# Attention probabilities transposed by DMA in place of TensorE, and projections over four PSUM banks

## The edit

The probabilities of a batch, hi and lo halves and the 257th key, lie in one row buffer of 17 blocks of 128 columns (float16, 544 KB over 128 partitions), one buffer for each of the two batches. The SyncE queue transposes each buffer with one DMA transpose as soon as its low halves and last key are there; the 33 transposes of a step on TensorE and their copies on VectorE and ScalarE are gone. The last key's probabilities are now formed on GpSimd by three small operations a batch. The loads of the context, before in a loop of their own, are issued behind the transposes of a step. The PSUM banks BE and BF, where the transposes went, are given to the projections, which rotate over four banks. Attention of the second batch stands behind v_proj(0).

```diff
+P_BLOCKS = 2 * KC * LM // P + 1
...
-        proj_banks = (BA, BB)
+        proj_banks = (BA, BB, BE, BF)
...
-        p_all = xa.take([2, PAIRS, L + 1], F16)
-        p_hl = [p_all[:, n] for n in range(2)]
+        p_rows = [xa.take([P_BLOCKS * P], F16) for _ in range(PB)]
...
-        pT = xa.take([PB, 2, 2, KC, P], F16)
-        p_last = xa.take([P], F16)
-        pT_last = xa.take([P], F16)
+        pT = [xa.take([P_BLOCKS, P], F16) for _ in range(PB)]
+        p_last_f = xa.take([PAIRS], F32)
...
+            def p_transposed(m):
+
+                for b in range(PB):
+                    sp.wait_ge(s["p_lo"], m * 8 + (4 + 4 * b))
+                    sp.wait_ge(s["p_last_ready"], m * 2 + (1 + b))
+                    if m > 0:
+                        sp.wait_ge(s["pv_ps"], m * 2 - 1 + b)
+                    sp.dma_start_transpose(pT[b], p_rows[b]).then_inc(s[f"pt_landed{b}"], 16)
+
+            def load_ctx(st, par):
+
+                sp.wait_ge(s["split_lo"], st - 1)
+                sp.dma_start(ctx_stage[par], i["ctx_t"][st]).then_inc(s[f"ctx_landed{par}"], 16)
+
+            load_ctx(2, 0)
+            for m in range(STEPS):
+                p_transposed(m)
+                if m + 3 < STEPS:
+                    load_ctx(m + 3, (m + 1) % 2)
...
+            def last_keys(m, b):
+
+                js = slice(b * KC, b * KC + KC)
+                pool.wait_ge(s["recip_done"], m * 2 + (1 + b))
+                pool.sem_inc(s["pool_waits"], 1)
+                g.tensor_tensor(p_last_f[:, js], sm[:, js, LM], recip[:, js], ALU.mult).then_inc(s["last_f32"], 1)
+                pool.wait_ge(s["last_f32"], m * 2 + (1 + b))
+                pool.sem_inc(s["pool_waits"], 1)
+                both = p_last_f[:, js].unsqueeze(1).broadcast_to((P, 2, KC))
+                g.tensor_copy(p_last[b][:, :, 0, js], both).then_inc(s["last_f16"], 1)
+                pool.wait_ge(s["last_f16"], m * 2 + (1 + b))
+                pool.sem_inc(s["pool_waits"], 1)
+                g.tensor_tensor(p_last[b][:, :, 1, js], both, p_last[b][:, :, 0, js], ALU.subtract
+                                ).then_inc(s["p_last_ready"], 1)
...
                 def k_proj(c):
                     if cur:
-                        pe.wait_ge(s["proj_free"], from_zero(n0 + c - 1))
-                        split_product(proj_banks[c % 2][:], wk, ctx_hl[par],
+                        pe.wait_ge(s["proj_free"], from_zero(n0 + c - 3))
+                        split_product(proj_banks[c][:], wk, ctx_hl[par],
...
-                    pe.wait_ge(s["p_lo"], st * 8 - 4)
-                    p_transposes(0)
...
                 k_proj(2)
-                if prev:
-                    pe.wait_ge(s["p_last_ready"], st)
-                    pe.wait_ge(s["pv_free"], from_zero(st * 2 - 2))
-                    m.transpose(BH[:, 0:P // 2].bitcast(F16), p_last, ident16).then_inc(s["pt_ps"], 1)
-                    pe.wait_ge(s["pt_dve"], st * 3 - 2)
-                    pe.wait_ge(s["pt_act"], st * 2 - 1)
-                    p_transposes(1)
                 k_proj(3)
                 if prev:
                     pe.wait_ge(s["vl_ready"], st)
-                    for b in range(PB):
-                        pe.wait_ge(s["pt_dve"], st * 3 - 1 + b)
-                        pe.wait_ge(s["pt_act"], st * 2 - 1 + b)
-                        attention(b)
+                    pe.wait_ge(s["pv_free"], from_zero(st * 2 - 2))
+                    pe.wait_ge(s["pt_landed0"], st * 16)
+                    attention(0)
                 v_proj(0)
+                if prev:
+                    pe.wait_ge(s["pt_landed1"], st * 16)
+                    attention(1)
```

More of the change, by code:

```diff
@@ L175, in perceiver_block @@
         p_off = xa.at
-        p_all = xa.take([2, PAIRS, L + 1], F16)
-        p_hl = [p_all[:, n] for n in range(2)]
+        p_rows = [xa.take([P_BLOCKS * P], F16) for _ in range(PB)]
+        p_hl = [[z[:, n * KC * LM:(n + 1) * KC * LM].rearrange("p (c x) -> p c x", c=KC) for z in p_rows] for n in range(2)]
+        p_last = [z[:, 2 * KC * LM:2 * KC * LM + LAST_ROWS].rearrange("p (r n j) -> p r n j", r=2, n=2) for z in p_rows]
         pt_off = xa.at
-        pT = xa.take([PB, 2, 2, KC, P], F16)
-        p_last = xa.take([P], F16)
-        pT_last = xa.take([P], F16)
+        pT = [xa.take([P_BLOCKS, P], F16) for _ in range(PB)]
+        p_last_f = xa.take([PAIRS], F32)
         vl_all = xa.take([STEPS, P], F16, parts=LAST_ROWS)
@@ L262, in perceiver_block @@
         ctx_landed0 ctx_landed1 dft_landed idft_landed wt_landed0 wt_landed1 wt_landed2 ab_landed out_landed
-        vlast_stored vl_landed last_zero p_last_ready
+        vlast_stored vl_landed last_zero last_f32 last_f16 p_last_ready pt_landed0 pt_landed1
         ln_var ln_rstd ln_out tr_ps tr_hi tr_free w_hi w_lo bq_done q_ps q_f32 q_hi q_lo ctxl_split last_ps last_hi last_lo
         bias_ps bias_done x_biased proj_ps proj_hi proj_free split_hi split_lo s_ps s_free s_max s_neg exp_done
-        sums_sc recip_done p_hi p_lo q_ready vl_ready pt_ps pt_dve pt_act pv_ps pv_hi pv_free att_copied
+        sums_sc recip_done p_hi p_lo q_ready vl_ready pv_ps pv_hi pv_free att_copied
         wo_ps x1_done fold_ps fold_hi fold_free wt_sums ab_split abias_ps abias_done wt_hi wt_lo spec_ps spec_done
@@ L332, in _ @@
                              ).then_inc(s["vl_landed"], 16)
[L333 to L342, removed]
+            def p_transposed(m):
[13 more added lines that the diff above has]
+                    load_ctx(m + 3, (m + 1) % 2)
+                if m + 3 == STEPS:
+                    sp.wait_ge(s["split_lo"], STEPS)
+                    for n in range(2):
+                        sp.dma_start(dft[n], i["dft16"][n]).then_inc(s["dft_landed"], 16)
+                    sp.dma_start(idft, i["idft"]).then_inc(s["idft_landed"], 16)
             def load_piece(e, n, done):
@@ L400, in _ @@
             pool.wait_ge(s["bias_done"], 1)
-            g.memset(p_last, 0.0).then_inc(s["last_zero"], 1)
-            pool.wait_ge(s["last_zero"], 2)
+            for b in range(PB):
+                g.memset(p_rows[b][:, 2 * KC * LM:], 0.0).then_inc(s["last_zero"], 1)
+            pool.wait_ge(s["last_zero"], 3)
             def weight_sums(k):
@@ L420, in step @@
                                     ).then_inc(s["vl_ready"], 1)
[L421 to L426, removed]
+                    last_keys(st - 1, 1)
                 if cur:
@@ L444, in step @@
                     last.then_inc(s["att_copied"], 1)
+                if cur and prev:
+                    last_keys(st, 0)
             step(0, prev=False)
@@ L450, in _ @@
                             ).then_inc(s["x_biased"], 1)
+            last_keys(0, 0)
             weight_sums(0)
@@ L590, in k_hi @@
                         act.wait_ge(s["proj_ps"], n0 + c + 1)
-                        hi(kT[0][:, c, :, 0:LM], proj_banks[c % 2][:].rearrange("p (b x) -> p b x", b=PB),
+                        hi(kT[0][:, c, :, 0:LM], proj_banks[c][:].rearrange("p (b x) -> p b x", b=PB),
                            SK / (SX * SW)).then_inc(s["proj_hi"], 1)
@@ L599, in v_hi @@
                         act.wait_ge(s["proj_ps"], n0 + 5 + t)
-                        hi(v_hl[0][:, t, :], proj_banks[t % 2][:], 1.0 / SW).then_inc(s["proj_hi"], 1)
+                        hi(v_hl[0][:, t, :], proj_banks[t][:], 1.0 / SW).then_inc(s["proj_hi"], 1)
                     else:
@@ L614, in p_hi, with attention_hi @@
                     for j in range(b * KC, b * KC + KC):
[L615 to L621, removed]
+                        hi(p_hl[0][b][:, j - b * KC, :], sm[:, j, 0:LM], recip[:, j:j + 1]).then_inc(s["p_hi"], 1)
+                def attention_hi(b):
+                    act.wait_ge(s["pv_ps"], st * 2 - 1 + b)
+                    for r in range(HC):
+                        rows = slice(r * DK, (r + 1) * DK)
+                        last = hi(att_st[0][rows, :, b, :],
+                                  (BG, BH)[b][rows, :].rearrange("p (c x) -> p c x", c=KC)[:, :, r * S:(r + 1) * S],
+                                  1.0 / SP_)
+                    last.then_inc(s["pv_hi"], 1)
                 if prev:
@@ L628, in step @@
                 k_hi(1)
-                if prev:
-                    pt_copy(0)
                 if nxt:
@@ L634, in step @@
                 k_hi(2)
-                if prev:
-                    pt_copy(1)
                 k_hi(3)
@@ L641, in step @@
                     act.wait_ge(s["att_copied"], from_zero(st - 1))
-                    for b in range(PB):
[L643 to L649, removed]
+                    attention_hi(0)
                 v_hi(0)
+                if prev:
+                    attention_hi(1)
                 if mixing is not None:
@@ L877, in k_lo @@
                         dve.wait_ge(s["proj_hi"], n0 + c + 1)
-                        lo(kT[1][:, c, :, 0:LM], proj_banks[c % 2][:].rearrange("p (b x) -> p b x", b=PB),
```

(42 more changed lines are left out.)

## What the kernel has to compute

```python
def _L0_xattn_ref(query, key, value, mask, Wq, bq, Wk, bk, Wv, bv, Wo, bo):
    B, S, D, H = (2, 1024, 512, 16)
    ...
    K = key @ Wk.T + bk
    V = value @ Wv.T + bv
    ...
    scores = jnp.einsum('bhqd,bhkd->bhqk', Q, K) / jnp.sqrt(jnp.float32(DK))
    scores = jnp.where(mask == 0, -jnp.inf, scores)
    weights = jax.nn.softmax(scores, axis=-1)
    attn = jnp.einsum('bhqk,bhkd->bhqd', weights, V)
    attn = attn.transpose(0, 2, 1, 3).reshape(b, -1, D)
    return attn @ Wo.T + bo
...
x = x + _L0_xattn_ref(_layernorm(x, axis=-1), ctx_1024, ctx_1024, mask, ...)
x = x + _L0_attn_ref(_layernorm(x, axis=-1), ...)
x = x + _L0_ffn_ref(_layernorm(x, axis=-1), ...)
```

## The kernel as it stood

| | |
|---|---|
| time, median of 3 | 904.05 us (903.9 to 905.18) |
| span of the profiled execution | 903.8 us |
| TensorE matmul busy | 855.8 us (95%) |
| VectorE busy | 670.7 us (74%) |
| ScalarE busy | 525.5 us (58%) |
| GpSimd busy | 272.6 us (30%) |
| chain that ended last | TensorE 68%, VectorE 13%, ScalarE 10% |
| mean DMA rate | 119 GB/s |

### Profiler output for the unedited kernel

How to read it: one execution, slowest core, us unless ns; L and a number is a source line. 1 busy time by engine, 2 the same in 40 slices (tenths; PEclk the granted TensorE clock), 3 DMA queues, 4 the chain that set the end, 5 groups by cost and what they waited for, 6 DMA issues and landing times.

```text
span 903.8 us, 19602 instructions
## 1 busy us (share of the span) xinstructions
PE 855.8 (95%) x7696; PEld 590.1 (65%) x7696; DVE 670.7 (74%) x1117; ACT 525.5 (58%) x1008; POOL 272.6 (30%) x241
## 2 busy tenths in 40 slices
PE   5979999999999999999999999999499999999994
PEld 3535555555655556555555664455499999999994
DVE  6957867777677777777687856888887887789750
ACT  3526655765566655666566622425557788777850
POOL 1393344232442224331343100002112323442232
PEclk9989999999999999999999999999699999999998
DMA  9440111101110011101010040211389888998911
GB/s 347 161 140 1 47 49 47 38 8 46 46 46 11 36 46 46 46 0 46 1 47 1 2 186 1 94 47 46 82 319 345 312 328 320 330 342 304 336 51 39
DMA packets 22493, 107.15 MB, mean 119 GB/s; under 512 B 5055, under 2 KB 7679, under 8 KB 11184
## 3 DMA queue, kind: packets, MB, share of 16 engines
q1 hardware_dynamic: 19872, 99.52, 30.4%
q0 software_dynamic: 2576, 7.02, 2.2%
HBM read 100.17 MB, written 6.88 MB: 118 GB/s over the span
## 4 chain that ended last, share of the span: by engine, by line
PE 68%; DVE 13%; ACT 10%; issue 6%; DMA 1%; SPq 1%; POOL 1%; ACTq 0%; DVEq 0%; POOLq 0%
PE bank L1263 52%; PE bank L1597 10%; ACT arena L531 5%; DVE arena L769 4%; DVE arena L902 3%; PE bank L1365 3%; ACT arena L608 3%; DVE arena L896 2%; ACT arena L729 1%; DMA arena<-l_dram,arena 1%; DMA arena<-in_mask 1%; DVE arena L904 1%; PE bank L1559 1%; DVE arena L784 0%; PE bank L1570 0%
## 5 line engine op out<-in xcount | busy, mean ns | idle before, releaser
L1263 PE MATMUL bank<-arena 128*128 128x512 f16 (+7 forms) x5296 | 690.9, 291 | 13.4 <-issue 4.6
L1263 PEld LDWEIGHTS bank<-arena 128*128 128x128 f16 (+1 forms) x5296 | 425.7, 99 | 262.4 <-issue 10.6
L531 ACT ACTIVATE arena<-arena 128x257 f16<-128x257 f32 (+3 forms) x293 | 252.5, 907 | 13.0 <-DMA arena<-in_wq_t 7.5
L531 ACT ACTIVATE arena<-bank 128x512 f16<-128x512 f32 (+2 forms) x319 | 135.2, 428 | 190.7 <-PE bank L1263 130.4
L769 DVE SCALAR_TENSOR_TENSOR arena<-arena 128x2048 f16<-128x2048 f32 (+2 forms) x95 | 207.8, 2201 | 30.2 <-ACT arena L531 30.2
L769 DVE SCALAR_TENSOR_TENSOR arena<-bank,arena 128x512 f16<-128x512 f32 (+1 forms) x286 | 143.5, 506 | 101.6 <-ACT arena L531 97.0
L1597 PE MATMUL bank<-arena 128*128 128x160 f16 x1536 | 110.0, 233 | 0.6
L1597 PEld LDWEIGHTS bank<-arena 128*128 128x128 f16 x1536 | 106.1, 98 | 2.2 <-DVE arena L1199 1.8
L608 ACT ACTIVATE arena<-arena 128x257 f32<-128x257 f32 x128 | 63.5, 498 | 65.3 <-DVE arena L904 65.3
L481 POOL DMA_INDIRECT out<-arena x16 | 45.8, 2860 | 132.1 <-DVE arena L1194 129.7
L424 POOL COPY arena<-arena 128x32 f16<-128x32 f16 x16 | 3.8, 236 | 228.6 <-DVE arena L918 228.6
(11 more groups left out here) (100 smaller groups left out, 462.9 us busy)
## 6 DMA issues: line engine op xcount, KB each, us to landing
arena<-in_w SPq DMA_DIRECT2D x64, 1024.0 KB, 5.2
arena<-in_ctx_t SPq DMA_DIRECT2D x16, 1024.0 KB, 4.7
arena<-in_awt SPq DMA_DIRECT2D x3, 1024.0 KB, 6.8
l_dram<-arena SPq DMA_DIRECT2D x4, 512.0 KB, 3.7
x_dram<-arena SPq DMA_DIRECT2D x1, 2048.0 KB, 12.9
arena<-in_x_t SPq DMA_DIRECT2D x2, 512.0 KB, 4.3
arena<-in_wq_t SPq DMA_DIRECT2D x1, 1024.0 KB, 7.4
arena<-in_x_t SPq DMA_DIRECT2D x1, 1024.0 KB, 9.9
```

Source lines behind the costliest of these rows:

```text
L531: return a.activation(dst, src, ACT.Copy, scale=scale)
L1263: last = m.matmul(out_ap, w, x, start=(n == 0), stop=(n == len(pairs) - 1))
```

## Expected

The prediction took TensorE to bound the attention stage (28.48 us busy in a 28.60 us step). From 904 us it subtracted 30 for the transposes and 1 for the banks, giving 873 us, range 864 to 910.

## Timing with the edit

The kernel now needs 2.7% less time.

The change makes the kernel faster: 878.92 us (median of 8) beside 903.84 us for the kernel before on the same chip, a ratio of 0.9733 (95% interval 0.9718 to 0.9747). The spans of the profiled executions are 879.4 and 903.8 us. The executions of the changed kernel fall into two groups: 878.3 to 879.0 us with a mean granted clock of TensorE of 0.981 to 0.984, and 880.0 to 882.6 us with 0.977 or 0.978. The profiled one, at 881.23 us and 0.977, is of the second group.

What follows compares the result with a forecast made beforehand.

Steps and rivals of the forecast that it cites:

- main term: Attention stage, TensorE: 33 transposes out of each of 16 steps save 1.9 us a step, 30 us in all.
- The transfer is hidden: Attention steps: transposing 544 KB lands after 4 to 6 us; 6.5 us available for the first, 8 for the second, narrowly.
- The strongest rival: Attention steps: 8 us per transfer, the second 7 us late every step, about 985 us; "slower" was given 0.26.
- The banks: Projections in the attention stage: four banks free them from waiting for evictions; 0.12 us idle a step, 1 us in all.
- GpSimd's small new operations fit into its idle time: GpSimd in the attention steps: its small new operations find room in idle time; no cost was added for them.
- The sum: Whole kernel: 904 - 30 (transposes) - 1 (banks) = 873 us.

## Afterwards

### Why the prediction was right, and where its terms were off

**The main cause.** TensorE bounded the attention stage (28.48 us busy in a step of 28.60), and the change took 33 transposes of 128 x 128 out of each of its 16 steps. With the DMA transposing kept and 33 useless transposes put back on TensorE the kernel took 901.3 us beside 878.9, and the step 28.33 us beside 26.49: 1.84 us a step. I had read 1.9 us from the two gaps between projections in the timeline (the start of the first transpose to the start of the next projection), which was the right way to read it; the busy times of the rows (2 x 1.06 + 0.22 us) overlap their neighbours and would have made it 2.3. The direction, the bottleneck and the size of the main term were right: 873 us predicted, 878.9 measured.

**The transfer is hidden, as predicted, but more narrowly.** I had put the landing at 4 to 6 us by the plain copies of 512 and 1024 KB (3.7 and 4.7 us); it was 4.4 us for 544 KB. The strongest rival, blocks leaving the transposing path at a rate that makes 8 us of a transfer, did not come about: between 119.85 and 446.85 us TensorE never waited. The Trainium skill, Advanced Engine Details and Errata, section X-Bar Transpose (TRN2), says that transposing DMAs on this chip are as fast as regular ones; the 4.4 us agree. For the second transfer I had 8 us, from low halves ready at 342.0 to an attention that begins at 350.0. It had 5.4 us: in the steady step it went out at 330.50, behind low halves that had become slow, and attention of the second batch began at 335.9. With a landing after 4.4 us, 1 us was to spare, where the prediction's figures gave 2 to 4.

**The banks: right sign, much too small.** I gave four banks about 1 us, because TensorE idled only 0.12 us a step before. In the steady step they were already worth more: the wait for a bank in front of the second key projection moved the matmuls behind it by 0.29 us, and it is gone in both kernels with four banks, with the transposes on TensorE or without (no run separates the banks from the PSUM copies that VectorE lost with them). And the transposes had stood between the projections and given VectorE and ScalarE time to empty two banks. With the projections back on two banks, the rest of the change kept, the kernel took 908.6 us: the banks are worth 29.7 us once the transposes are gone. The idle time before a change does not price a buffer whose cover the change removes.

**The order of attention was a condition of the gain.** I gave it no price of its own; one projection of 2.75 us of the 8 us for the second transfer came from it. With attention of the second batch back in front of the first value projection TensorE waited 1.2 to 1.5 us in every steady step and the kernel took 904.0 us, the time before.

**The failed step is "GpSimd's small new operations fit into its idle time".** They fit by their length (three of 0.2 us), but GpSimd works in the program's order, and the new ones wait for the softmax. What stands behind them moved: the sums of the mixing weights, at 60.3 us before, now began at 76.0. The second sum and the multiplication behind it ran beside VectorE's low halves of the probabilities, which then took 4.99 us in place of 1.67. That sent the first transfer out late, and TensorE waited 2.28 us for it; behind the wait its granted clock was 0.61 over 4 us, so the 1.2 GHz level for most of them. The low halves were late in the same way in the next step (5.00 us, a wait of 1.75, the clock at 1.00) and, beside the last sums, near the end (a wait of 1.73). With those sums put in front of the last keys' operations the low halves took 1.67 us again and the kernel 872.3 us, 6.6 us less. That the DMA is not what slows VectorE a run without any DMA transposes shows: the low halves of the second batch, beside GpSimd's query tile, took the same 3.23 us as with them. The Trainium skill, GPSIMD Engine Reference, section 1. Specifications, says that GpSimd shares its SBUF interfaces with VectorE and contends with VectorE instructions that have two SBUF inputs; the low halves are such instructions (probabilities and high halves, both in SBUF), and the 1.66 against 3.23 us agree.

**The sum.** The steady step fell by 2.13 us (28.62 to 26.49), 1.84 for the transposes and 0.29 for the wait for a bank, not by the 1.9 + 0.06 that I had. Sixteen such steps would be 34.1 us, and the measured gain is 24.9 us. The traces show where the other 9 us went. The twelve steps in the middle gained 25.6 us. The stretch in front of them, from the first scores to the attention of the second step, got longer, 57.4 us in place of 55.2, although it too lost its transposes; and from the attention of the fourteenth step to the end of the stage 1.1 us were gained, where two steady steps give 4.3. With the sums moved, these two stretches gained 3.8 and 3.3 us: most of the loss is the misplaced sums, and some 1.5 us stay open. So 873 us lies this close partly by luck: the banks' term, 3.6 us too small over 16 steps, made up for part of the 9 us at the edges that the sum did not have.

### What to carry to other kernels

Where TensorE is busy all the time, as here, transposes that a DMA does instead were worth the gap between the starts of the neighbouring groups; what decides is whether the landing (4.4 us for 544 KB here) fits between the producer and the use, and reordering the use by one projection was the difference between all of the gain and none. Work that is taken out from between others was also their cover: look at which buffers were only just free in time because of it. And a small operation with a late wait, put into an engine's fixed order, moves all that stands behind it; check what that work now runs beside.

### What the runs showed of the hardware

- A DMA transpose of 17 blocks of 128 x 128 float16, SBUF to SBUF, landed 4.4 us after its issue (5.2 at most) and kept the issuing queue for 2.4 us (median; 2.1 to 3.2); a plain 512 KB store landed in 3.6 us in the same profile. Two a step, issued 4.3 us apart, were hidden behind TensorE's work.
- Four VectorE operations of 128 x 256 with two SBUF inputs took 1.66 us alone, 3.23 us beside GpSimd's 128 x 512 multiplications and 4.99 us beside its 128 x 1024 subtraction and the 32 x 1024 multiplication behind it; the 3.23 us were the same with and without transfers in flight.
- After 2.28 us without work TensorE's granted clock was 0.61 over the next 4 us, and 0.96 over the 4 us behind those. It did not always fall: after 1.75 us without work it stayed at 1.00, and with the old order of attention, after waits of 2.28 and 2.21 us with 1.72 us of work between them, it was 1.00 from 88 to 96 us.
